# A two-layer sandwich network: tiles turned by TensorE instead of DMA, the middle stage split between the sequences, the residual added without norm shifts, and layer 0 begun with values

### Which function is being tuned?

```python
# layer 0: single-head attention (scores tril'ed, not masked, then softmax), then a gated FFN with token shift
x = x + _layernorm(_L0_attn_ref(_layernorm(x), Wq, bq, Wk, bk, Wv, bv))
x = x + _layernorm(_L0_ffn_ref(_layernorm(x), W_r, W_k, W_v, mu_r, mu_k))
# layer 1: 16 heads of 64, gelu, projection with an inner residual, then a SiLU-gated FFN with 3072 hidden
x = x + _layernorm(_L1_attn_ref(_layernorm(x), Wq, Wk, Wv, Wpost))
x = x + _layernorm(_L1_ffn_ref(_layernorm(x), w_gate, w_up, w_down))

# the parts:
# L0 attn: softmax(tril(Q K^T) / 32) V
# L0 ffn:  sigmoid(xr W_r^T) * (relu(xk W_k^T)^2 W_v^T), xr and xk mix x with the token before
# L1 attn: A = gelu(softmax(Q K^T / 8) V);  returns X + A Wpost
# L1 ffn:  (silu(x wg^T) * (x wu^T)) wd^T
```

### What was edited?

1. Turning. All normed tiles of layer 0 and of the middle are turned by TensorE (eight 128x128 transposes into the PSUM bank `p_t`) and copied out by ScalarE; the gelu output and the last FFN's input are turned by TensorE through the two `ab` banks and copied out by VectorE. The tiles for layer 1's projections then go to memory (`h_out`), and come back a group at a time (`h2_in`).
2. Middle split. The middle stage does the layer-0 FFN of all eight groups, but the projections of layer 1 of the first sequence only (half a group beside each FFN). The projections of groups 4, 5 and 6 run between the steps of the first sequence's attention (64 calls of two steps, spread over 72 products less the first four), those of group 7 beside the first output projections of layer 1.
3. Residual. The residual is kept without the shift of the norms: one VectorE instruction does `x + scale * o`. GpSimd sums the shifts of a tile up in `shift`, and the last norm adds them. ScalarE's two norm passes, VectorE's `p_norm` and GpSimd's adds go. The squares of `relu` in the middle move from VectorE to ScalarE.
4. Start. Layer 0 begins with the values of the first three tiles, whose weight is loaded first, in four pieces of rows; the product of the query and key weights comes after the values of tile 7.

```diff
 def layer0(self):
+        for T in range(3):
+            self.prep(T)
+        for T in range(3):
+            self.until("flip", "a", T)
+        for part in range(4):
+            self.put("v0_part", part)
...
+        for T in range(3, 8):
...
+            self.first_v(T)
         for n in range(16):
...
             self.put("m", n)
             self.tick(8 * U)
...
-        for T in range(8):
-            if T % 2 == 0:
-                self.prep(8 + T // 2)
-            self.first_v(T)
 def middle(self):
         self.put("middle")
-        for G in range(7):
+        halves = [h for g in range(4) for h in ((self.q_first, g), (self.q_second, g))]
+        for G in range(8):
             for ti in range(4):
                 self.f_tile(4 * G + ti)
...
             self.mix("r", G + 1, 2.3)
             for p in range(4):
                 self.keys(G + 1, p)
...
-            for ti in range(4):
-                self.v_tile(4 * G + ti)
...
-            for p in range(4):
-                self.qk(G, True, p)
...
-            for p in range(4):
-                self.qk(G, False, p)
+            if G == 0:
+                self.after(20.0, lambda: self.h2_in(0))
+            else:
+                half, g = halves[G - 1]
+                half(g)
...
+        self.q_first(3)
+        self.q_second(3)
...
 def beside(self):
-        for is_q in (True, False):
-            for p in range(4):
-                self.n_qk(6, is_q, p)
-        for T in range(28, 32):
-            self.n_f_tile(T)
-        for T in range(28, 32):
-            self.n_v_tile(T)
...
+        n, free = 0, 4
+        for G in (4, 5, 6):
+            for _ in self.projections(G):
+                n += 1
...
+                while self.n_att * (72 - free) < 64 * (n - free):
+                    self.go(1)
 # before, deal(): credit += 4 / 3 calls of go(1) for each product of eight matmuls
+    def first_ffn(self):
+        last = self.projections(7)
...
+        for T in range(4):
...
+            for w in self.w_post(T, T < 2):
+                yield w
+                yield next(last)
+        yield from last
...
+        yield from self.gate_up(0)
 # TensorE
+        elif step == "a_flip":
+            n, = k
+            b, who = P.ab["a_flip", n]
+            ab_free(pe, S_, who)
+            pe.wait_ge(S_.gelu, n + 1)
+            a = M.ar[:, n % 4 * D:(n % 4 + 1) * D]
+            for c in range(DC):
+                ins = nc.tensor.transpose(M.abt[b][:, c * 128:(c + 1) * 128], a[:, c * 128:(c + 1) * 128], M.ident[:])
+            ins.then_inc(S_.a_turned, 1)
 # ScalarE
         elif step == "flip":
...
+            elif kind == "b":
+                act.wait_ge(S_.carry, G + 1)
+                dst = M.hx3[:, :, 16 + ti * 128: 16 + (ti + 1) * 128]
+            else:
+                dst, src = M.h[n % 2][:], M.p_t[:]
+            do(dst, src, AF.Identity).then_inc(S_.flipped, 1)
+        elif step == "k_sq":
...
+            do(M.ka[:, 2 * p * TG:(2 * p + 2) * TG], t[:], AF.Square).then_inc(S_.ka, 1)
 # VectorE (x2 and x3 alike)
+        elif step == "x1":
...
+            e.scalar_tensor_tensor(x[:], o[:], c(15), x[:], op0=ALU.mult, op1=ALU.add).then_inc(S_.x1, 1)
+        elif step == "a_flip":
...
+            e.tensor_copy(M.aa[:].rearrange("p (c s) -> p c s", s=TG)[:, :, ti * 128:(ti + 1) * 128],
+                          M.abt[P.ab["a_flip", n][0]].rearrange("p (c d) -> p c d", d=128)).then_inc(S_.a_flipped, 1)
 # SyncE
-                nc.sync.dma_start_transpose(out=dst, in_=M.h[n % 2][:]).then_inc(
-                    S_.d_turned[P.d_turn[kind, T][0]], 16)
+        elif step == "h_out":
...
+            go(out=SCR["h"][T], in_=M.h[n % 2][:]).then_inc(S_.h_out[n % 2], 16)
+        elif step == "h2_in":
...
+            go(out=h2_of(M, G)[:].rearrange("p (t e) -> p t e", e=D),
+               in_=SCR["h"][4 * G: 4 * G + 4].rearrange("t p e -> p t e")).then_inc(S_.h2_in, 16)
```

More of the change, by code:

```diff
@@ L86, in __init__ @@
         self.d_agg, self.d_fac = one("d_agg"), one("d_fac")
-        self.normed, self.turned, self.d_turned = one("normed"), one("turned"), some("d_turned", 2)
-        self.flip_act = one("flip_act")
+        self.normed, self.turned, self.h_out = one("normed"), one("turned"), some("h_out", 2)
+        self.h2_in = one("h2_in")
+        self.flipped = one("flipped")
         self.v0, self.v0_bias = one("v0"), one("v0_bias")
@@ L184, in __init__ @@
         t2 = [sb("b_t4", D, BF16)]
+        top, self.off = self.off, e1 - 8 * KB
+        late = [sb(f"b_t{i}", D, BF16) for i in range(5, 9)]
+        self.off = top
         self.f_n, self.c_n = norm("b_post"), norm("b_pre2")
@@ L326, in t2_free @@
         return
-    if who[0] == "kh":
+    if who[0] == "middle":
+        w.wait_ge(sems.x2, 32)
+        for T in (30, 31):
+            stored(w, sems, P, T)
+    elif who[0] == "kh":
         w.wait_ge(sems.ka, who[1] + 1)
@@ L551, in flip @@
             self.put("flip", kind, T)
-            if not by_dma(kind, T):
-                self.tick(1.1)
+            if kind == "c":
+                self.h_outs[n % 2] += 16
+                self.h_out[T] = n % 2, self.h_outs[n % 2]
+                self.after(2.0, lambda: self.put("h_out", T))
+            self.tick(0.5)
         self.after(lag, apply)
@@ L594, in layer0 @@
         self.put("l0_load")
+        for T in range(3):
[4 more added lines that the diff above has]
+            self.put("v0_part", part)
+            if part < 3:
+                self.prep(3 + part)
+            self.tick(12 * U)
+        for T in range(3):
+            self.after(0.6 + 1.3 * T, lambda T=T: self.put("v0_bias", T))
+        for T in range(3, 8):
+            if T < 5:
+                self.prep(T + 3)
+            self.first_v(T)
         for n in range(16):
@@ L666, in root @@
             self.put("o_root", T)
[L667 to L671, removed]
+            self.after(3.2, add)
         def add():
@@ L748, in out, with h2_in @@
             self.after(12.0, lambda: self.load_xt(32 + T + 4))
-        self.after(4.6, norm)
+        self.after(4.6, add)
+    def h2_in(self, g):
+        for ti in range(4):
+            self.until("h_out", 4 * g + ti)
+        self.put("h2_in", g)
     def v_tile(self, T):
-        self.until("flip", "c", T)
         self.take_pair("v1", T)
@@ L825, in deal @@
             self.put("qk_n", *who)
[L826 to L861, removed]
-        self.take_ab("nqk", *who, 1)
-        self.put("nqk", *who, 1)
-        self.put("qk_sq", *who)
-        self.deal()
-        self.sum_due = who
+    def projections(self, G):
+        self.until("h2_in", G)
+        for T in range(4 * G, 4 * G + 4):
+            for h in range(2):
+                self.take_ab("nv", T, h)
+                self.put("nv", T, h)
+                self.tick(8 * U)
+                self.sums()
+                yield 8 * U
+        for is_q in (True, False):
+            for p in range(4):
+                who = G, is_q, p
+                self.take_ab("nqk", *who, 0)
+                at = self.take_t2("q1", *who)
+                self.put("nqk", *who, 0)
+                self.tick(8 * U)
+                self.sums()
+                yield 8 * U
+                self.store_t2(at, "qk", *who)
+                self.take_t2("q2", *who)
+                self.take_ab("nqk", *who, 1)
+                self.put("nqk", *who, 1)
+                self.put("qk_sq", *who)
+                self.tick(8 * U)
+                self.sums()
+                self.sum_due = who
+                yield 8 * U
+        if G < 6:
+            self.after(2.5, lambda: self.h2_in(G + 2))
@@ L879, in beside @@
-        for T in range(28, 32):
-            self.n_v_tile(T)
-        self.put("wp_load")
-        for is_q in (True, False):
-            for p in range(4):
-                self.n_qk(7, is_q, p)
-                if is_q and p == 1:
+        n, free = 0, 4
+        for G in (4, 5, 6):
+            for _ in self.projections(G):
+                n += 1
+                if n == free:
                     self.until("x2_out", 31)
@@ L889, in beside @@
                         self.load_x2(T)
-                    for n in range(NW):
-                        self.put("w_in", n)
-        self.deal()
-        self.bound(1)
+                    for k in range(NW):
+                        self.put("w_in", k)
+                while self.n_att * (72 - free) < 64 * (n - free):
+                    self.go(1)
     def go(self, n):
@@ L902, in finish @@
     def finish(self, J):
+        if J and J % 8 == 0:
+            self.until("gelu", J // 8 - 1)
+            self.until("a_flip", J // 2 - 1)
         self.put("fin", J)
@@ L906, in finish, with gelu, flip @@
         if J % 8 == 7:
-            self.after(2.5, lambda: self.put("gelu", J // 8))
+            self.after(2.5, lambda: self.gelu(J // 8))
+    def gelu(self, G):
+        def flip(n):
+            if n % 4:
+                self.until("a_flip", n - 1)
```

(126 more changed lines are left out.)

528 lines of the change are left out of this document (255 added, 273 removed).

### What did one profiled run look like?

One profiled execution on the slowest core, in us unless ns is written; L12 is line 12 of the kernel. 1 busy time (PEld: TensorE's weight loads), 2 busy tenths in 40 slices (PEclk: granted clock), 3 DMA queues, 4 the chain that ended last, 5 costly groups with the idle time before them and its releaser, 6 DMA issues.

```text
span 3058.3 us, 58130 instructions; the slowest of 8 cores (3048.8 to 3058.3 us)
## 1 busy us (share of the span) xinstructions
PE 2804.0 (92%) x20426; PEld 1291.3 (42%) x20806; DVE 1375.5 (45%) x2336; ACT 1667.0 (55%) x1756; POOL 691.4 (23%) x1164
## 2 busy tenths in 40 slices
PE   6889998799999978878999989989989999999998
PEld 3434443344444433333444444444444444444433
DVE  2545577466566532242253262262252352442543
ACT  3343434244443457866647848758758658668210
POOL 2344546133333301020030040030030120220311
PEclk9999999899999999998999999999999999999999
DMA  8664868778756542738654544444554454353442
GB/s 159 163 175 135 188 142 175 155 174 174 173 142 149 130 136 77 182 104 192 173 150 152 163 142 158 153 150 140 146 164 156 125 180 146 120 184 123 115 141 90
DMA packets 357804, 458.40 MB, mean 150 GB/s; under 512 B 210832, under 2 KB 241552, under 8 KB 356368
## 3 DMA queue, kind: packets, MB, share of 16 engines
q1 hardware_dynamic: 340656, 414.81, 46.7%
q0 software_dynamic: 16864, 39.85, 9.0%
HBM read 361.25 MB, written 105.91 MB: 153 GB/s over the span
## 4 chain that ended last, share of the span: by engine, by line
PE 77%; DVE 7%; issue 5%; DMA 4%; ACT 3%; POOL 3%; SPq 1%; DVEq 0%; POOLq 0%; ACTq 0%
PE ps L1068 11%; PE ps L1354 11%; PE ps L1361 11%; PE ps L1372 9%; PE ps L1061 9%; PE ps L1318 8%; PE p_t L1334 5%; PE p_n L1334 4%; PE ps L1181 3%; PE ps L1106 3%; PE p_n L1061 2%; DVE c_o L1812 1%; ACT c_pt L1517 1%; DMA b_hx<-r_h 1%; DMA a_wkT<-l_wkT 1%
## 5 line engine op out<-in xcount | busy, mean ns | idle before, releaser
L1517 ACT ACTIVATE c_pt<-ps,negm 128x1024 bf16<-128x1024 f32 x1024 | 1081.3, 1113 | 361.0 <-PE ps L1320 360.9
L1354 PE MATMUL ps<-c_h,c_wg 128*128 128x512 bf16 x1383 | 334.6, 382 | 42.7 <-DMA c_h<-c_h 23.3
L1842 DVE SCALAR_TENSOR_TENSOR c_th<-c_th,ps 128x512 f32<-128x512 f32 x192 | 132.1, 688 | 518.6 <-ACT c_th L1530 518.6
L1318 PE MATMUL ps<-c_q,c_k 64*128 64x512 bf16 x1024 | 316.2, 384 | 49.9 <-ACT c_pt L1517 39.5
L1361 PE MATMUL ps<-c_h,c_wu 128*128 128x512 bf16 x1523 | 361.1, 379 | 0.7
L1372 PE MATMUL ps<-c_wd,c_hh 128*128 128x512 bf16 x1475 | 338.7, 380 | 16.3 <-DVE c_o L1806 10.3
L1320 PE MATMUL ps<-c_q,c_k 64*128 64x512 bf16 x1024 | 317.3, 385 | 0.0
L1334 PE MATMUL p_t<-c_v,c_pt 128*128 128x65 bf16 x4096 | 278.7, 196 | 24.3 <-DVE c_ar L1788 24.3
L1334 PEld LDWEIGHTS p_t<-c_v,c_pt 128*128 128x128 bf16 x4096 | 187.0, 98 | 220.1 <-issue 219.9
L1334 PE MATMUL p_n<-c_v,c_pt 128*128 128x65 bf16 x4096 | 272.6, 194 | 0.0
L277 POOL TENSOR_SCALAR c_pof<-c_pof 128x1 f32<-128x1 f32 x32 | 6.1, 192 | 1147.9 <-DVE c_pof L272 1147.9
(11 more groups left out here) (204 smaller groups left out, 3853.7 us busy)
## 6 DMA issues: line engine op xcount, KB each, us to landing
c_wg<-s_wg SPq DMA_DIRECT2D x192, 256.0 KB, 2.9
c_wu<-s_wu SPq DMA_DIRECT2D x192, 256.0 KB, 3.8
c_v<-s_v SPq DMA_DIRECT2D x64, 576.0 KB, 5.6
s_x<-r_xt SPq DMA_DIRECT2D x64, 512.0 KB, 5.1
c_k<-s_k SPq DMA_DIRECT2D x64, 512.0 KB, 4.4
r_xa<-x SPq DMA_DIRECT2D x32, 512.0 KB, 4.8
r_xt<-x SPq DMA_DIRECT2D x32, 512.0 KB, 4.1
r_xa<-s_x SPq DMA_DIRECT2D x32, 512.0 KB, 5.5
```

The lines of the kernel that those rows point to most:

```text
L1318: mm(bank[:, 0:512], k_[0:64, tc * 128:(tc + 1) * 128], q_[0:64, :], start=True, stop=True, tile_position=(0, 0))
L1354: ins = mm(M.ab[0], M.wg[n % NW][:, dc * 128:(dc + 1) * 128], M.h3[:, dc * TG:(dc + 1) * TG], start=(dc == 0), stop=(dc == DC - 1))
L1517: do(M.pt[n % 4][:], M.pair[n % 2], AF.Exp, bias=M.negm[:, at:at + 1]).then_inc(S_.exp, 1)
L1842: e.scalar_tensor_tensor(M.cth[n % 2][:], M.cth[n % 2][:], 1.0, M.ab[0], op0=ALU.add, op1=ALU.mult).then_inc(S_.gate_ev, 1)
```

### How fast was the old version?

| what | before |
|---|---|
| time, median of 3 runs | 3055.63 us (3051.88 to 3058.34) |
| span of the profiled execution, the slowest core | 3058.3 us |
| spans of the 8 cores | 3048.8 to 3058.3 us |
| TensorE (PE) busy | 2804.0 us, 92% |
| ScalarE (ACT) busy | 1667.0 us, 55% |
| VectorE (DVE) busy | 1375.5 us, 45% |
| GpSimd (POOL) busy | 691.4 us, 23% |
| TensorE's share of the chain that ended last | 77% |
| DMA packets, of these under 512 B | 357804, 210832 |
| mean granted TensorE clock | 0.971 |

### Faster or slower?

Run time went up by 2.5%.

The changed kernel takes 3134.8 us (median; 3133.4 to 3134.8 us) against 3055.6 us before: ratio 1.0247, 95% interval 1.0215 to 1.0280. It is 2.5%, some 76 us, slower. (Some executions, of the kernel before as well, ran in a disturbed state of the chip, some per cent longer; all times, ratios and ranges here are of undisturbed runs.) Differences in us between the times of two kernels are worked out from their ratios, since the kernel before took 3058 to 3068 us beside the experiments.

What follows compares the result with a forecast made beforehand. TensorE was taken to bound the kernel nearly everywhere; 80 us of turning plus 15 of stalls, less 60 idle, 25 clock, 12 start and 12 later waits, gave -14 us: about 3042 us, 8 in 10 between 2990 and 3090.

Steps and rivals of the forecast that it cites:

- Work added to TensorE is paid in full: Nearly everywhere, TensorE bounds the kernel; turning 152 more tiles there costs at most 93 us, taken as 80 us.
- 15 us of new stalls: Fused residual adds load VectorE and copies of turned tiles load ScalarE; 15 us of new stalls were put on that.
- The clock rises, 25 us: From 1070 to 1529 us, the clock rises from 0.93 to the 0.99 of the next stretch, saving 25 us.
- 60 us of idle time back between 1070 and 1529 us: There the split gives fewer attention calls per product and the transposes' wait goes: 60 of 80 us idle back.
- The start saves 12 us: At the start, smaller weight pieces save 12 us of the 23.4 us wait for the query weight.
- 12 us from DMA waits later and a shorter last add: After the start, fewer DMA waits and a shorter last add save some 12 us.
- The rival, 3075 us: Full middle: VectorE's chains become the wait, transposes cost all 93 us, stalls 35 us; slower overall was given 0.33.

### Why was the prediction wrong?

The main cause of the slowdown is the turning on TensorE in the last stage: 64 tiles, the gelu output and the last FFN's input. With these alone turned by DMA again the kernel took 3012 to 3022 us, 0.9848 of the kernel before, where the whole change is 1.0247; that is 122 us for 64 tiles. From the first score of layer 1 to the end, half of the difference is TensorE standing still (115.4 us idle against 53.5), for the tile to be normed and for VectorE's copy that frees the PSUM bank; 39.9 us are the turns themselves, and some 21 us the other products at a lower clock. Point by point (TensorE's busy and idle times of the whole span and of its stretches before are those of core 3, since the trace of the slowest core, 6, lacks 380 matmul records):

- **"Work added to TensorE is paid in full", 80 us, at most 93.** The work was under-sized: TensorE spent 102.1 us on turns, 4.9 before, so 97 were added. But it was not paid as such: with seven of eight transposes left out of every turn the kernel gained only some 18 us, because TensorE then waited longer for the same events.
- **"15 us of new stalls". This is the step that failed.** The forecast had TensorE's idle time fall by 69 us (60 + 12 + 12 won, 15 lost). It went from 228.8 to 230.0 us. That is 70 of the 90 us by which the sum was off; the added work is 17 more. The hole between 1070 and 1529 us gave back 47 us, but the two stretches that had been nearly full took them again: 30 us more idle in the middle (612 to 1070 us), 16 from 1529 to 2900 us. In the profile after, TensorE is idle 111.4 us in front of the turns and some 45 us more for VectorE's copies in front of other products (21.6 before the down product, 15.0 before the output projection, 8.7 in smaller groups). The forecast counted what the new copies and adds load onto VectorE and ScalarE as busy shares. What counts is order: TensorE takes its steps in the order of its list, so a turn stops all products behind it until the tile is normed; and a turn takes one of two PSUM banks, which the next output projection or down product then awaits until the copy gets its turn on VectorE. Such a copy takes 0.68 us; in the case read from the timeline it started 2.3 us after the turn, and TensorE stood still for 2.0 us. With the copies alone left out the kernel gained some 50 us; with the wait for the last FFN's norm alone gone, nothing.
- **"The clock rises, 25 us".** It did where the hole was filled (0.93 to 0.98 from 1070 to 1529 us). But new stops brought new drops: after the 2.0 us of idleness the granted clock was 0.50, and 16 matmuls took 5.24 us instead of 3.62. The products of the last stage took some 21 us longer than with these tiles turned by DMA, at a mean clock of 0.98 against 1.00.
- **"60 us of idle time back between 1070 and 1529 us".** Right in its mechanism, somewhat over in size: 74.6 us became 27.8, and the scores' wait for exponentials 4.9 us instead of 39.5. (The 80 us that the prediction read hold some false gaps of missing records.)
- **"The start saves 12 us".** The wait for the query weight (23.4 us) went, and one of 19.9 us for the first normed tiles took its place; TensorE was busy 3.1 us more in the first 76 us. The last scores of layer 0 still came 12 us earlier (460.8 instead of 473.0 us), with other waits of that layer gone as well.
- **"12 us from DMA waits later and a shorter last add".** The DMA waits went, but from 1529 to 2900 us TensorE is idle 64.5 us, where it was 48.2: the waits for the norm and the copies more than replaced them. Behind TensorE's last product the kernel takes 9.4 us instead of 10.2.
- **The rival, 3075 us, had the right direction.** It put the loss in the middle, into VectorE's chains. There TensorE's idle time did grow (1.2 to 31.3 us between 612 and 1070 us), but with the tiles of layer 0 and the middle turned by DMA as well the kernel took 0.9828 of the kernel before, not to be told from 0.9848: there DMA transposes that landed late cost as much (TensorE waited 62.5 us for the mixed inputs).

The rest of the change is a gain: without TensorE's turns in the last stage the kernel takes 0.9848 (0.9819 to 0.9876) of the time before, 1.5% less. How much of it comes from the split, the residual and the start each was not tried. Nor was the bank's share told from that of VectorE's load: leaving out the copies takes away both.

### What carries over to other kernels?

A DMA transpose may be slow for one tile, but it holds up TensorE only where the tile is used too early: in the last stage that was 1.7 us for 64 tiles. A turn by TensorE needs its input ready, a PSUM bank, and another engine to empty that bank, and here these waits, with the clock that fell behind them, were the larger part of its cost: the transposes themselves were 40 of the 122 us. The Trainium skill, "VectorE: DVE Perf Modes", section "The three transpose paths", gives 390 ns for TensorE and 1309 ns for the DMA for a 128x128 block. Here, where the measurement decides, one such transpose by TensorE took 219 ns and eight in a row, a whole tile, 0.61 us; a tile by DMA took 3.4 us (gelu output) or 7.1 us (FFN input, medians) from issue to landing. And yet the kernel with the slower path was 122 us faster. So before work moves onto the engine that bounds, count for each added step what it waits for and what it holds, where it stands in the queues of both engines, and only then its duration.

### What did the runs show of the hardware that was not expected?

One store of 256 KB held TensorE up for most of 23.7 us. The turns of layer 0 and the middle waited 77.0 us in all, and these 23.7 us were a single stop. The chain of waits of the kernel after (start, us, step):

```profile
554.88 1.24 ACT r_h L1502
556.19 0.33 SPq L2170
556.62 23.13 DMA s_h<-r_h
579.89 1.25 ACT r_h L1502
581.38 1.03 PE p_t L1177 x8
```

The store of one turned tile took 23.1 us from issue to landing (the median of these stores is 6.9 us), issued 7 us after the reload of a group of 1 MB on the same queue and while weights were coming in; which of these held it up was not tried. ScalarE could not norm the next tile, since its buffer was still being stored, and TensorE waited for that tile.

Also unexpected was that the lower clock can follow so short an idle stretch: 2.0 us in front of an output projection at 1832 us, with a granted clock of 0.50 behind it, while after another stop, of 2.4 us at 1821 us, the next stretch is still at 1.00. So the price of one stop can't be read from its length alone.
